# Attention block on eight cores: tokens prepared in blocks of 512 inside the attention loop, scores by four 32-row tiles, copies within SBUF

**Profiler page.** The page is one execution under the profiler, slowest core; times in us unless marked ns, Lnnn a source line. Parts: engine busy times, 40 slices in busy tenths (PEclk is TensorE's granted clock), DMA queues, the critical chain, the costliest instruction groups (busy, mean ns, idle before and its releaser), DMA issues.

```text
span 197.3 us, 2731 instructions; the slowest of 8 cores (191.1 to 197.3 us)
## 1 busy us (share of the span) xinstructions
PE 174.9 (89%) x1113; PEld 71.6 (36%) x1113; DVE 59.7 (30%) x178; ACT 91.3 (46%) x114; POOL 19.4 (10%) x24
## 2 busy tenths in 40 slices
PE   7739989990799999999999999999999999988680
PEld 2237537880332323232323232323232323333150
DVE  7394958989930000000000000000000400008760
ACT  2244857750545454545454545555555555530120
POOL 8013521553000000000000000000000000000200
PEclk9985999998555555555555555555555555559996
DMA  4972000326234477720000000000000000000001
GB/s 69 239 249 23 2 0 5 99 66 185 80 101 139 94 190 202 209 81 3 12 1 0 3 3 10 0 0 3 0 0 10 8 0 0 0 0 3 2 3 32
DMA packets 6450, 10.50 MB, mean 53 GB/s; under 512 B 1010, under 2 KB 4370, under 8 KB 6434
## 3 DMA queue, kind: packets, MB, share of 16 engines
q1 hardware_dynamic: 6291, 10.29, 19.7%
q10 hardware_dynamic: 144, 0.00, 0.0%
HBM read 7.98 MB, written 1.91 MB: 50 GB/s over the span
## 4 chain that ended last, share of the span: by engine, by line
PE 73%; DVE 10%; DMA 9%; ACT 2%; POOL 1%; issue 1%; SPq 1%; DVEq 0%; POOLq 0%
PE ps L650 33%; PE ps L635 31%; DMA Q_op<-q_scr 5%; DMA x_tm<-x_dram 4%; PE ps L472 2%; DVE stat L750 1%; PE ps L479 1%; DMA k_scr<-k_parts 1%; DVE rec_T L983 1%; PE ps L499 1%; PE ps L488 1%; PE ps L511 1%; POOL tail_small L347 1%; DVE sp_tm L796 1%; DVE vT L792 1%
## 5 line engine op out<-in xcount | busy, mean ns | idle before, releaser
L454 ACT ACTIVATE probs<-ps 128x1024 f32<-128x1024 f32 x64 | 65.3, 1024 | 67.4 <-PE ps L635 67.4
L635 PE MATMUL ps<-Q_op,K_op 73*128 73x256 bf16 x256 | 65.9, 414 | 5.9 <-DMA Q_op<-q_scr 5.9
L650 PE MATMUL ps<-probs,V_op 128*32 128x256 f32 x512 | 68.8, 635 | 0.0
L635 PEld LDWEIGHTS ps<-Q_op,K_op 73*128 73x128 bf16 x256 | 28.0, 131 | 64.1 <-issue 55.0
L966 DVE COPY O_sb<-ps 128x256 f32<-128x256 f32 x4 | 1.7, 424 | 110.2 <-PE ps L650 110.2
L650 PEld LDWEIGHTS ps<-probs,V_op 128*32 128x32 f32 x512 | 13.3, 142 | 26.3 <-issue 26.1
L479 PE MATMUL ps<-ones_bf 128*128 128x512 bf16 x52 | 15.9, 456 | 2.9 <-POOL tail_small L347 1.4
L347 POOL TENSOR_TENSOR tail_small<-tail_small,half 128x2 f32<-128x2 f32 x1 | 0.8, 755 | 136.5 <-DVE tail_small L1000 136.5
L479 PEld LDWEIGHTS ps<-ones_bf 128*128 128x128 bf16 x52 | 5.5, 114 | 11.0 <-issue 4.4
L546 PE MATMUL ps<-fixed_sb,small 128*128 128x128 f32 x64 | 8.5, 281 | 0.3 <-DVE small L849 0.3
L546 PEld LDWEIGHTS ps<-fixed_sb,small 128*128 128x128 f32 x64 | 7.7, 190 | 1.2 <-DVE small L849 0.5
(11 more groups left out here) (181 smaller groups left out, 121.0 us busy)
## 6 DMA issues: line engine op xcount, KB each, us to landing
K_op<-k_scr SPq DMA_DIRECT2D x16, 288.0 KB
k_scr<-k_parts SPq DMA_DIRECT2D x12, 128.0 KB, 2.9
x_tm<-x_dram SPq DMA_DIRECT2D x4, 256.0 KB, 7.5
Q_op<-q_scr SPq DMA_DIRECT2D x2, 288.0 KB
wmod_sb<-wmod_dram SPq DMA_DIRECT2D x1, 384.0 KB, 8.2
w_att_sb<-w_att_dram SPq DMA_DIRECT2D x1, 256.0 KB, 7.3
wg_f<-wgt_dram SPq DMA_DIRECT2D x1, 192.0 KB, 6.6
wu_f<-wut_dram SPq DMA_DIRECT2D x1, 192.0 KB, 6.4
```

Of the source, the lines that this page charges most:

```text
L454: act.activation(probs[:, j % RING, :], score_slot(j), ACT.Exp).then_inc(S["exped"], 1)
L635: ins = pe.matmul(score_slot(j)[:, i // 2, QT * (i % 2):QT * (i % 2 + 1)], K_op[0:rows, kt // TPB, h, at_k:at_k + P], Q_op[0:rows, h, :], ...
L650: ins = pe.matmul(sums(g)[32 * i:32 * (i + 1), :], V_op[:, kt, VW * h:VW * h + 32], probs[:, j % RING, QT * i:QT * (i + 1)], start=kt == 0 ...
```

**Old kernel.**

| | before |
|---|---|
| time, median of 3 runs | 198.85 us (198.82 to 199.24) |
| profiled execution, span of the slowest core | 197.3 us |
| spans of the eight cores | 191.1 to 197.3 us |
| TensorE busy | 174.9 us, 89% of the span |
| ScalarE busy | 91.3 us, 46%, of which the 64 exponentials 65.3 us |
| VectorE busy | 59.7 us, 30% |
| share of the chain that ended last: products, line 650 | 33% |
| the same: scores, line 635 | 31% |
| mean granted TensorE clock of the slowest core | 0.646 |

**Computes.**

```python
# x: 2048 x 128, 16 heads of 8 dimensions
sa, ca, ga, sb, cb, gb = silu(c) @ wmod            # six rows of 128; ga, gb kept at least 0.25 from zero
h = layernorm(x) * (1 + ca) + sa
v = log_map(mu, project(h))                        # clip, square root, arccosh, one factor per token
q, k, vv = v @ Wq.T, v @ Wk.T, v @ Wv.T            # per head 8 wide
g = eta + 0.1 * tanh(tanh((h - mu) @ W1.T + b1) @ W2.T + b2)     # eta = (-1, 1, ..., 1)
sc = (q * g) @ k.T / sqrt(8)                       # 16 heads, 2048 x 2048
at = softmax(sc)
x = x + ga * project(project(mu) + 0.1 * (at @ vv) @ Wo.T)
h = layernorm(x) * (1 + cb) + sb
x = x + gb * ((silu(h @ Wg.T) * (h @ Wu.T)) @ Wd.T)              # hidden size 384
```

**Modification.** The 2048 tokens go through the kernel in four blocks of 512. Only block 0 is prepared ahead of the loop. The loop takes block after block, and inside a block the four groups of heads; a pair of the old steps is now one unit. The preparation of the next block runs on VectorE, GpSimd and ScalarE during the loop, and its TensorE work is put between the pairs in six pieces per block (two of transposes, two of keys, two of values), from pairs 3, 11 and 19.

Keys and queries are no longer laid out through DRAM. Key parts (high, middle, low and a row of ones) are copied from SBUF to SBUF so that one head takes 32 rows, 8 dimensions of 4 parts each. The query operand holds one of the three query parts in each of three slices. A score tile is three accumulating matmuls of 32 rows, and four heads stand in the four row tiles of the array. The three slots of two banks stay; a pair uses two of them, so a pair's scores wait for the first exponential of the pair before, and there are four buffers of exponentials. The sums of all four head groups stay in PSUM (banks 6 and 7), zeroed at the start. The softmax bound is taken from the keys of block 0. Square roots go to GpSimd's power instead of ScalarE with a correction step, activation tables are loaded by explicit preloads, the sums are placed and divided in two halves, the output projection is split in two accumulating parts, the column tiles of the feed-forward matmuls are gone, and the check of the sums runs between instructions of the tail.

```diff
-RING = 3
-CW = 32
-COLS = P // CW
-FAC_BANKS = ((6, 4), (5,), (0,), (4,))
-V_BANK = (6, 7, 6, 7)
-W_LOADS = 3
-LATE = (2, 3)
-K_SQUARED = (0, 3, 2)
-
-ORDER = ([(g, kt) for g in (0, 1) for kt in range(TPB)] + [(g, kt) for g in (0, 1) for kt in range(TPB, NT)]
-         + [(g, kt) for g in range(2, NG) for kt in range(NT)])
+SLOTS = 3
+PROBS = 4
+
+
+ORDER = [(b, g, t) for b in range(NB) for g in range(NG) for t in range(TPB)]
+
+TRANSPOSES, KEYS, VALUES = range(3)
+
+
+INSERT_AT = {}
+for _b, _pair in ((1, 3), (2, 11), (3, 19)):
+    for _i, _what in enumerate((TRANSPOSES, TRANSPOSES, KEYS, KEYS, VALUES, VALUES)):
+        INSERT_AT[_pair + _i] = (_what, _b, _i % 2)
+LOG_AT = {4: 1, 21: 2, 37: 3}
...
+            load_x(0)
+            sp.wait_ge(x_in[0], 16)
             sp.dma_start(fixed_sb[:, :], fixed).then_inc(S["fixed_in"], 16)
-            for dst, src in ((w1_sb[:, :], w1t), (w2_sb[:, :, :], w2t),
-                             (w_att_sb[:, :, :], w_att)):
-                sp.dma_start(dst, src).then_inc(S["w_in"], 16)
+            sp.dma_start(w1_sb[:, :], w1t).then_inc(S["w_m1"], 16)
+            sp.dma_start(w_att_sb[:, 0:2, :], w_att[:, 0:2, :]).then_inc(S["w_kq"], 16)
+            sp.dma_start(w2_sb[:, :, :], w2t).then_inc(S["w_m2"], 16)
+            load_x(1)
+            sp.dma_start(w_att_sb[:, 2:5, :], w_att[:, 2:5, :]).then_inc(S["w_vo"], 16)
...
+            def load_part(g, n):
+
+                sp.dma_start(K_op[n:P:KS, 0, g, :], k_parts[rows_of(g), 0, n, :]).then_inc(K_loaded[0][g], 16)
+
+            def load_k(b, g, of, loaded):
+
+                sp.dma_start(K_op[:, b, g, of], k_parts[rows_of(g), b, :, of]).then_inc(loaded, 16)
+
+            def load_q(g):
+
+                for r in range(PARTS):
+                    sp.dma_start(Q_op[r:P:KS, g, :, :], q_parts[rows_of(g), :, :]).then_inc(Q_loaded[g], 16)
+
+            sp.wait_ge(S["ones_bf_ready"], 1)
+            sp.dma_start(K_op[PARTS:P:KS, 0, 0, :], ones_bf[0:RT, :]).then_inc(K_loaded[0][0], 16)
+            sp.wait_ge(S["Q_zero"], 1)
+            sp.wait_ge(S["k_hi"], 1)
+            load_part(0, 0)
+            sp.wait_ge(S["q_hi"], 1)
+            sp.wait_ge(S["q_mid"], 1)
+            sp.wait_ge(S["q_low"], 1)
+            load_q(0)
+            sp.wait_ge(S["k_mid"], 1)
+            load_part(0, 1)
+            sp.wait_ge(S["k_low"], 1)
+            load_part(0, 2)
+            sp.wait_ge(S["shift_ready"], 1)
+            sp.dma_start(Q_op[PARTS:P:RT, :, 0, :], shift_bf).then_inc(S["shift_in"], 16)
+            sp.wait_ge(S["parts_ones"], 1)
+            for g in range(1, NG):
+                load_q(g)
+                load_k(0, g, slice(0, BT), K_loaded[0][g])
...
             for b in range(1, NB):
-                for n in range(PARTS):
-                    store_k(b, n)
-                sp.wait_ge(k_st[b], 16 * PARTS)
-                load_k(0, b)
-            for b in range(1, NB):
-                load_k(1, b)
-            for g in range(2, NG):
-                for b in range(NB):
-                    load_k(g, b)
+                for half in range(2):
+                    sp.wait_ge(S["k_hi"], before(b) + half + 1)
+                    sp.wait_ge(S["k_mid"], before(b) + half + 1)
+                    sp.wait_ge(S["k_low"], before(b) + half + 1)
+                    for g in range(NG):
+                        load_k(b, g, slice(QT * half, QT * (half + 1)), K_half_loaded[b - 1][g][half])
 
...
+            keep_warm(6, bank(4))
+            pe.wait_ge(S["k_low"], 1)
+            keep_warm(4, bank(4))
+            pe.wait_ge(S["shift_ready"], 1)
+            keep_warm(5, bank(4))
...
+            def score(p, pair):
+
+                b, g, t = ORDER[2 * pair]
+                if p == 0 and pair == 0:
+                    pe.wait_ge(S["q_left"], 1)
+                    pe.wait_ge(S["shift_in"], 16)
+                    pe.wait_ge(S["kmax_ready"], 1)
+                    pe.wait_ge(S["k_left"], 1)
+                    pe.wait_ge(S["v_done"], 1)
+                    pe.wait_ge(S["z_ready"], 1)
+                if p == 0 and t == 0:
+                    if b == 0:
+                        pe.wait_ge(Q_loaded[g], 16 * PARTS)
+                        pe.wait_ge(K_loaded[0][g], 16 if g else 16 * KS)
+                if p == 0 and b:
+                    pe.wait_ge(K_half_loaded[b - 1][g][t // 2], 16)
+                if pair:
+                    pe.wait_ge(S["exped"], STEPS * p + 2 * pair - 1)
+                if p == 0 and pair - 1 in INSERT_AT:
+                    what, of, half = INSERT_AT[pair - 1]
+                    if what == TRANSPOSES:
+                        pe.wait_ge(S["vT_dve"], before(of) + half + 1)
+                    if what == KEYS:
+                        pe.wait_ge(S["k_kept"], 2 * (of - 1) + half + 1)
+                    if what == VALUES:
+                        pe.wait_ge(S["v_done"], before(of) + half + 1)
+                for k in range(2):
+                    for n in range(PARTS):
+                        for i in range(GH):
+                            rows = slice(RT * i, RT * (i + 1))
+                            ins = pe.matmul(score_slot(2 * pair + i // 2)[:, i % 2, QT * k:QT * (k + 1)],
+                                            K_op[rows, b, g, P * (t + k):P * (t + k + 1)], Q_op[rows, g, n, :],
+                                            start=n == 0, stop=n == PARTS - 1, tile_position=(RT * i, 0))
+                ins.then_inc(S["scores"], 1)
+
+            def product(p, pair):
+
+                b, g, t = ORDER[2 * pair]
+                pe.wait_ge(S["exped"], STEPS * p + 2 * pair + 2)
+                if p == 0 and g == 0:
+                    pe.wait_ge(S["v_done"], before(b) + t // 2 + 1 if b else 1)
+                for k in range(2):
+                    kt = TPB * b + t + k
+                    for i in range(GH):
+                        h = GH * g + i
+                        at = BT * (i % 2) + QT * k
+                        ins = pe.matmul(sums(g)[32 * i:32 * (i + 1), :],
+                                        V_op[:, kt, VW * h:VW * h + 32], probs[:, (2 * pair + i // 2) % PROBS, at:at + QT],
+                                        start=False, stop=kt == NT - 1 and g % 2 == 1, tile_position=(0, 32 * i))
+                if kt == NT - 1 and g % 2:
+                    ins.then_inc(S["pv_done"], 1)
...
+            def insert(pair):
+
+                if pair not in INSERT_AT:
+                    return
+                what, b, half = INSERT_AT[pair]
+                to = bank_of(what, b, half)
+                pe.wait_ge(S["exped"], 2 * pair)
+                if what == TRANSPOSES:
+                    transposes(b, half, to)
+                if what == KEYS:
+                    pe.wait_ge(S["vT_dve"], before(b) + half + 1)
+                    pe.matmul(to, wk_sb, vT[:, b % 2, QT * half:QT * (half + 1)], start=True, stop=True)\
+                        .then_inc(S["k_ps"], 1)
+                if what == VALUES:
+                    values(b, to, range(2 * half, 2 * half + 2))
...
+                for pair in range(STEPS // 2 + 1):
+                    if pair < STEPS // 2:
+                        score(p, pair)
+                        if p == 0:
+                            insert(pair)
+                    if pair == STEPS // 2:
+                        place(p, 0)
+                    if pair:
+                        product(p, pair - 1)
+                pe.wait_ge(S["norm"], 2 * p + 1)
+                for t in range(NQ):
+                    project_out(t, 0)
                 pe.wait_ge(S["ffn_ready"], 3)
-                pe.wait_ge(S["o_evac"], NG * (p + 1))
...
                 for j in range(STEPS):
-                    act.wait_ge(S["scores"], STEPS * p + j + 1)
-                    act.activation(probs[:, j % RING, :], score_slot(j), ACT.Exp).then_inc(S["exped"], 1)
-                act.activation(spare_col[:, 0:1], half[:, 0:1], ACT.Tanh)
+                    if p == 0 and j in LOG_AT:
+                        log_of(LOG_AT[j])
+                    act.wait_ge(S["scores"], STEPS // 2 * p + j // 2 + 1)
...
+            def split_keys(b, half):
+
+                n = before(b) + half + 1
+                of = slice(QT * half, QT * (half + 1))
+                hi, mid, low = (k_parts[:, b, i, of] for i in range(PARTS))
+                dve.wait_ge(S["k_ps"], n)
+                dve.tensor_copy(k_f[:, of], bank_of(KEYS, b, half)).then_inc(S["k_kept"], 1)
+                dve.wait_ge(S["k_kept"], n - 1)
+                dve.tensor_copy(hi, k_f[:, of]).then_inc(S["k_hi"], 1)
+                dve.wait_ge(S["k_low"], n - 1)
+                k_left(n, k_f[:, of], hi, rk[:, of])
+                dve.wait_ge(S["k_left"], n)
+                dve.tensor_copy(mid, rk[:, of]).then_inc(S["k_mid"], 1)
+                k_low(n, rk[:, of], mid, low)
...
+            for b in range(1, NB):
```

(241 more changed lines are left out.)

823 lines of the change are left out of this document (254 added, 569 removed).

**After the run.** The edit saved 38.8% of the run time.

| | before | after |
|---|---|---|
| time, median | 198.84 us | 121.9 us (121.3 to 124.11) |
| ratio after to before | | 0.6116, 95% interval 0.6099 to 0.6132 |
| span of the profiled execution | 197.3 us | 122.2 us |
| first score of the slowest core | 50.7 us | 28.2 us |
| last product of the slowest core | 176.9 us | 102.2 us |

The account below looks back on a forecast made before the run. The prediction took TensorE in the loop, at 1.2 GHz, as the bound. It summed 29 us to the loop's start, 84 for the loop, 19 for the tail and 1.5 outside the span to 133.5, say 134 us, range 122 to 165.

Parts of the forecast that it names:

- The bound: In the old loop, TensorE at 1.2 GHz sets the pace: 1.98 us a step, while ScalarE needs only 1.02 us.
- The start of the loop: Ahead of the loop, the query layout through DRAM and most token preparation go: loop starts at 29 us instead of 50.7.
- The clock: In the loop, 2.4 GHz was expected to hold, with full-row scores and fillers up to the loop; otherwise near 180 us total.
- The feared stall at the first insert: At the loop's first insert, a stall could trigger the clock staying at 1.2 GHz, with a total near 180 us.
- the price of the row-tiled scores: In each pair of the loop, 24 row-tiled score matmuls were put at 1.0 to 1.3 us.
- the 2.35 us for a pair: In the loop, products of 1.0 us, scores and their wait for the exponential before give 2.35 us, 75 us for 32.
- Inserts and waits: In the loop, inserts add 6 us and waits for VectorE at the first ones 3 us.
- The tail: Behind the loop, 20.4 us loses 1.4 with smaller divisions and merged checks, leaving 19 us.
- the 1.5 us outside the span: Time outside the kernel's span, added to the forecast sum as 1.5 us.

**Why the prediction was right in direction and 12 us too slow.**

Main cause of the outcome: the loop's TensorE clock rose from 1.2 to 2.4 GHz. Of 76.9 us saved that accounts for about 51. The shorter way to the loop (first score at 28.2 in place of 50.7 us) gives 22.5, and the rest is small.

How the 51 are shown: the kernel before takes 123 us from first to last score on every core. With nothing changed but filler matmuls, whose results nobody reads, up to its loop, the three cores that kept 2.4 GHz took 70.5 to 72.2 us, so 51 to 52 us less; with fillers and scores over 128 rows, all eight took 72.3 to 73.7 us in the one run of six in which all had the full clock. The changed kernel takes 69.2 us where the clock never falls. All else that it does inside the loop, new score layout, longer work on block after block, sums kept in PSUM, nets only 1 to 5 us more, since ScalarE is the floor: 64 exponentials of 1.02 us are 65 us, and before it needed only half of each 1.98 us step.

Point by point:

- The bound. The prediction named TensorE at 1.2 GHz, with a step of 1.98 us against 1.02 us of ScalarE. Right; the changed loop runs at ScalarE's pace, 2.05 us per pair of steps.
- The start of the loop. Predicted 29 us in place of 50.7, measured 28.2. Right: the 9.2 us wait for queries through DRAM is now 1.77 us for the last copy, and three quarters of the tokens wait until the loop.
- The clock. The prediction expected 2.4 GHz to hold because scores fill all rows and fillers run up to the loop. The level was right, the reason only half, so that part of the forecast was in part luck. Fillers alone leave the old kernel at 195.74 us: in the profiled execution five cores lost 2.4 GHz at or just behind a wait for keys and never regained it in the loop. Scores over 96 or 128 rows, added alone to the old kernel, do bring it back, at 152.97 (one run) and 162.78 us. But the changed kernel regains it even without fillers (123.19 us), and with only 72 of 128 rows filled besides (123.93 us). So full rows are enough in the old loop and not needed in the new one; what in the new one does it stays open. It also hardly waits for DMA: its slowest core's TensorE idled 0.8 us for one, ahead of the first score. In the old kernel with fillers such waits added up to 1.2 to 5.2 us on the five cores that lost the clock, and to 1.0 to 2.6 us on the three that kept it, so their sum alone does not decide.
- The feared stall at the first insert (a piece of the next block's preparation put between two pairs), which the prediction thought might bring the clock down. It did not come; the clock did fall on three cores about 2 us into the loop, for 3.4 us, which cost them 1.3 us.
- The step that failed is the price of the row-tiled scores, put without a row at 1.0 to 1.3 us per pair, and with it the 2.35 us for a pair. Measured were 0.77 to 0.86 us for the 24 matmuls; with products of 1.07 us TensorE needs 1.9 us, less than ScalarE's two exponentials, and the pair takes 2.05 us. 32 times 0.3 is 9.6 of the 10 us by which the loop came out shorter. A pair has six groups of four row tiles. From the start of the scores to the start of what follows it takes 0.77 to 0.83 us, so 0.128 to 0.138 us per group, while one score matmul over 73 rows of the old loop at 2.4 GHz takes 0.135 us (four in 0.54 us). Four row tiles cost what one matmul does.
- Inserts and waits. Predicted 6 and 3 us. Eighteen inserts at 0.1 to 0.36 us over a plain pair are about 5 us, the low clock at the start cost 1.3, and the last products follow 3.4 us behind the last scores' start. The loop from first score to last product took 74.0 us on the slowest core (28.2 to 102.2) in place of 84.
- The tail. Predicted 19 us behind the loop. Measured 20.0 on core 4, where the clock fell to 0.50 for about 3 us in the feed-forward part, and 18.0 on core 5, where it did not.

Sum on the slowest core: 28.2 + 74.0 + 20.0 = 122.2 us, against 29 + 84 + 19 = 132, before the 1.5 us outside the span. That execution took 124.11 us; the median of the four is 121.9.

The Trainium skill, "TensorE: Matmul & The Clock Gate", section "HAM oscillation — how this bites in real kernels", says that waits for a DMA between bursts of matmuls put the clock back to the lower level. The old kernel with fillers agrees: after a wait of 2.78 us for keys the granted clock went from 1.00 to 0.50. The Trainium skill, on the same page, section "What you observe", has sustained matmuls bring the clock up after some microseconds. The trace agrees for the changed loop (back after 3.4 us on three cores) and not for the old one, which stayed at 0.50 through 123 us without a gap; the measurement decides. The Trainium skill, same page, section "Measured speedup vs the span model", gives 3.07 times for four row tiles at 512 columns. Here, at 256 columns, four tiles in 0.128 to 0.138 us beside one 73-row matmul in 0.135 us show hardly a loss; the measurement decides.

**What to carry to other kernels.**

Read the granted clock of the bounding stretch first: a loop that is 100% busy on TensorE at 0.50 may have half its time to give, and neither fillers ahead of it nor a busy queue secure the higher level. Test whether the loop can regain the clock, by entering it after an idle stretch, and not only whether it holds it; here zero rows added to the old scores, at no cost in columns, were enough for nearly a quarter of the time (152.97 in place of 199 us, one run). Then look for the next engine's floor, since it caps what the clock can give: here ScalarE at 65 us of a 69 us loop.

**What the runs showed of the hardware.**

- The level of the clock depends on its history. The same old loop with fillers ahead of it, four 73-row score matmuls and eight float32 product passes per step, ran at 1.00 for 70 us on three cores, and at 0.50 for 85 us on a core that had lost the clock at a wait of 2.78 us. Waits for keys went before each such loss, but not by a plain length: one core lost it with a single wait of 1.2 us, one kept it through a wait of 1.5.
- Rows that add nothing count for the clock: 23 or 55 more rows, zero in the query operand and nearly all zero in the key operand, brought it back on every core, by 55 to 61 us after the loop's start at 52 to 54 us. They also seem to hold it: in the old kernel with scores over 128 rows cores at 1.00 stayed there through waits for keys of up to 2.8 us, and with 96 rows one of eight fell, for 3.4 us. With 73 rows and fillers five of eight fell for the rest of the loop.
- A third level was granted: 0.81 on two cores of a die from about 27 us on, ahead of the loop, while the die's other two stood at 1.00. It came in all three runs of the old kernel with scores over 128 rows and in five of six with fillers added, on two to four cores each, and cost 10 to 14 us per core (spans of 158 to 163 us in place of 147 to 151). The changed kernel, whose scores fill all 128 rows too, shows no core below a mean of 0.97.
- Four row tiles of 32 rows x 256 columns took 0.128 to 0.143 us per group of four at 2.4 GHz (24 matmuls in 0.77 to 0.86 us), and 24 of them 1.47 us at 1.2 GHz.
